# A selective-scan layer with a mixture of eight experts: a reordering of VectorE's work at the layer norm, one split moved from ScalarE to VectorE, a bias transfer and two matmuls moved

### Which function is being tuned?

```python
# x: (4, 1024, 128), float32; 192 inner channels; 8 experts (top 2) and one shared
x_inner, z = split(x @ W_in.T); xc = silu(conv3(x_inner) + conv_b)
dt = softplus(xc @ dt_w.T + dt_b); A_exp = exp(A * dt)
y = cumsum(xc * dt * A_exp, axis=1) * A_exp + xc * Dp       # over 512 tokens or more
x = layernorm(x + (y * silu(z)) @ W_out.T)                  # this is x1
scores = softmax(x @ gate_w.T); top_vals, top_idx = top_k(scores, 2)
combine = sum(one_hot(top_idx, 8) * top_vals[..., None], axis=1)
for k in range(8):
    h = silu(x @ w1[k] + b1[k]) * (x @ w3[k] + b3[k])
    acc += combine[:, k] * (h @ w2[k] + b2[k])
acc += silu(x @ sw1 + sb1) * (x @ sw3 + sb3) @ sw2 + sb2
return layernorm(x + acc)
```

### Which lines change?

VectorE's order at the layer norm is changed: the statistics of chunk 3 and the variances of the second half now come ahead of the scaling of chunk 0, and the scaling of chunk 2 ahead of the scores. The high part of x1's first half is written by VectorE instead of ScalarE, between the scaling of chunk 2 and the scores. The transfer of `b2` is issued ahead of the last two groups of `w13`. The two matmuls that add the second half of x1 to the sum are moved from the biases to the place between the second layers of experts 3 and 4.

```diff
--- before.py
+++ after.py
@@ -196,8 +196,8 @@
             "x1_sums_done", "x1_var_ready", "x1_rstd_ready"))
         x1_squared = sem("x1_squared")
         x1_ready = [sem(f"x1_ready{c}") for c in range(NCH)]
-        x1_turned, x1_high, x1_copied, x1_low = (sem(n) for n in (
-            "x1_turned", "x1_high", "x1_copied", "x1_low"))
+        x1_turned, x1_copied, x1_low = sem("x1_turned"), sem("x1_copied"), sem("x1_low")
+        x1_high = [sem("x1_high0"), sem("x1_high1")]
         scores_scaled, shifted_ready, silu_ready, exp_steps, routing_steps = (sem(n) for n in (
             "scores_scaled", "shifted_ready", "silu_ready", "exp_steps", "routing_steps"))
         weights_split, weights_ready, weights_turned, weights_copied, weights_spread = (sem(n) for n in (
@@ -237,9 +237,9 @@
             sp.dma_start(wout_gate[:], w_out_gate).then_inc(wout_loaded, 16)
             sp.dma_start(group(w13_raw, 0), group(w13, 0)).then_inc(w13_loaded[0], 16)
             sp.dma_start(w2_turned[:], w2).then_inc(w2_loaded, 16)
+            sp.dma_start(b2_turned[:], b2).then_inc(b2_loaded, 16)
             for g in range(1, NG):
                 sp.dma_start(group(w13_raw, g), group(w13, g)).then_inc(w13_loaded[g], 16)
-            sp.dma_start(b2_turned[:], b2).then_inc(b2_loaded, 16)
 
             sp.wait_ge(rows_copied, 1)
             sp.dma_start(weights_dram, weight_rows).then_inc(rows_stored, 16)
@@ -437,7 +437,7 @@
             def early_expert_high(k, i):
                 at = slice(i * HALF, (i + 1) * HALF)
                 pe.wait_ge(w13_low, 1)
-                pe.wait_ge(x1_high, i + 1)
+                pe.wait_ge(x1_high[i], 1)
                 if k == 1:
                     pe.wait_ge(scores_scaled, 1)
                 for a, dst in enumerate((ps_g[k], ps_u[k])):
@@ -485,6 +485,8 @@
                 pe.wait_ge(ident_copied, 1)
                 for i in range(2):
                     pe.matmul(ps_sum[i], b2_hl[:], cT[:, i * HALF:(i + 1) * HALF], start=True, stop=False)
+
+            def add_x1_last():
                 pe.matmul(ps_sum[1], ident_r[:], x1h[:, HALVES[1]], start=False, stop=False)
                 pe.matmul(ps_sum[1], ident_r[:], x1l[:, HALVES[1]], start=False, stop=False)
 
@@ -540,7 +542,10 @@
             expert_1(6)
             expert_1(7)
             expert_1(8)
-            for k in (0, 1, 2, 3, 4, 8):
+            for k in (0, 1, 2, 3):
+                expert_2(k)
+            add_x1_last()
+            for k in (4, 8):
                 expert_2(k)
             for i in range(2):
                 for k in (5, 6, LAST):
@@ -602,10 +607,9 @@
                 out, src = w2_raw[:, blocks.start:blocks.stop], ps.rearrange("p (k d) -> p k d", d=P)
                 act.activation(out, src, ACT.Copy).then_inc(center_copied, 1)
 
-            def high_x1(i):
-                at = slice(i * HALF, (i + 1) * HALF)
-                act.wait_ge(x1_turned, i + 1)
-                act.activation(x1h[:, at], ps_turn[i], ACT.Copy).then_inc(x1_high, 1)
+            def high_x1_last():
+                act.wait_ge(x1_turned, 2)
+                act.activation(x1h[:, HALVES[1]], ps_turn[1], ACT.Copy).then_inc(x1_high[1], 1)
 
             def copy_x1(i):
 
@@ -700,9 +704,8 @@
             x1_inv_std(0)
             norm_x1(1)
             x1_inv_std(1)
-            high_x1(0)
             norm_x1(3)
-            high_x1(1)
+            high_x1_last()
             copy_x1(0)
             act.preload_act_table_set("silu_and_others")
             silu_scores()
@@ -836,9 +839,13 @@
                 dve.wait_ge(x1_rstd_ready, c // 2 + 1)
                 dve.tensor_scalar(r[:, c], ps_out[c][:, 0:P], rstd[:, c:c + 1], None, ALU.mult).then_inc(x1_ready[c], 1)
 
+            def high_x1_first():
+                dve.wait_ge(x1_turned, 1)
+                dve.tensor_copy(x1h[:, HALVES[0]], ps_turn[0]).then_inc(x1_high[0], 1)
+
             def low_x1(i):
                 at = slice(i * HALF, (i + 1) * HALF)
-                dve.wait_ge(x1_high, i + 1)
+                dve.wait_ge(x1_high[i], 1)
                 dve.tensor_tensor(x1l[:, at], ps_turn[i], x1h[:, at].bitcast(F32), ALU.subtract).then_inc(x1_low, 1)
 
             flat = lambda t: t[:].rearrange("p c e -> p (c e)")
@@ -998,11 +1005,12 @@
             x1_stats(0)
             x1_var(0)
             x1_stats(2)
-            norm_x1(0)
             x1_stats(3)
             x1_var(1)
+            norm_x1(0)
+            norm_x1(2)
+            high_x1_first()
             scale_scores(0)
-            norm_x1(2)
             scale_scores(1)
             low_x1(0)
             low_x1(1)
```

### What does the profiler show before the change?

How to read it: one execution, slowest core, us unless ns; L and a number is a source line. 1 busy time by engine, 2 the same in 40 slices (tenths; PEclk the granted TensorE clock), 3 DMA queues, 4 the chain that set the end, 5 groups by cost and what they waited for, 6 DMA issues and landing times.

```text
span 51.8 us, 904 instructions; the slowest of 8 cores (51.1 to 51.8 us)
## 1 busy us (share of the span) xinstructions
PE 46.8 (90%) x286; PEld 37.6 (72%) x286; DVE 37.0 (71%) x88; ACT 35.7 (69%) x61; POOL 29.8 (58%) x49
## 2 busy tenths in 40 slices
PE   3999989999999998799599999999999999999700
PEld 4998544424569987578499978787788998999500
DVE  0000299999949989978678899777798999965900
ACT  4500768899579999977669766926898498592600
POOL 5988977299041199699910029998998059400000
PEclk9999999999999999999999999999999999999985
DMA  0599689997100000000000000003599300000052
GB/s 0 122 312 196 196 253 325 274 276 275 47 6 0 0 13 0 0 0 6 0 6 0 0 0 0 9 3 66 71 228 333 130 0 0 0 0 0 0 140 62
DMA packets 2581, 4.34 MB, mean 84 GB/s; under 512 B 264, under 2 KB 1288, under 8 KB 2576
## 3 DMA queue, kind: packets, MB, share of 16 engines
q1 hardware_dynamic: 2576, 4.28, 29.9%
HBM read 4.00 MB, written 0.28 MB: 83 GB/s over the span
## 4 chain that ended last, share of the span: by engine, by line
PE 71%; ACT 10%; DVE 8%; issue 2%; POOL 1%; ACTq 0%; DVEq 0%
PE psD L267 7%; PE psD L301 6%; PE psZ L260 4%; PE psX L270 4%; PE psX L260 4%; PE psX L261 4%; PE psX L262 4%; PE psZ L262 3%; PE psZ L261 3%; PE psD L261 3%; PE psD L260 3%; PE psD L262 3%; PE psZ L270 3%; PE psD L306 3%; ACT L689 2%
## 5 line engine op out<-in xcount | busy, mean ns | idle before, releaser
L739 DVE SCALAR_TENSOR_TENSOR conv<-psX,lead,conv 128x256 f32<-128x256 f32 (+1 forms) x6 | 3.3, 572 | 6.3 <-ACT conv L558 6.2
L267 PE MATMUL psD<-const-float32-0.0 128*128 128x128 f32 x24 | 5.0, 377 | 0.8 <-PEq L1223 0.8
L267 PEld LDWEIGHTS psD<-const-float32-0.0 128*128 128x128 f32 x24 | 4.5, 284 | 0.7 <-issue 0.7
L558 ACT ACTIVATE conv<-psX,lead 128x256 f32<-128x256 f32 (+1 forms) x3 | 1.9, 630 | 3.5 <-PE psX L270 3.5
L1149 POOL TENSOR_TENSOR h_l<-conv,h_h 128x512 fp32r<-128x512 f32 x3 | 3.9, 1307 | 0.3 <-ACT h_h L673 0.2
L1149 POOL TENSOR_TENSOR h_l<-term,h_h 128x512 fp32r<-128x512 f32 x2 | 2.6, 1305 | 2.1 <-ACT h_h L673 2.1
L1138 POOL TENSOR_TENSOR w_l<-w_raw,w_h 128x768 fp32r<-128x768 f32 x2 | 3.6, 1812 | 0.0
L1125 POOL TENSOR_TENSOR w_l<-w_raw,w_h 128x384 fp32r<-128x384 f32 x3 | 3.1, 1021 | 0.2
L301 PE MATMUL psD<-xconv,wdt_sb 128*128 128x512 f32 x6 | 3.1, 627 | 0.0
L1144 POOL TENSOR_TENSOR b_hl<-b_raw,b_hl 9x128 fp32r<-9x128 f32 x1 | 0.4, 447 | 4.6 <-DVE comb L925 4.6
L270 PE MATMUL psX<-lead 128*128 128x258 f32 x8 | 2.9, 500 | 0.1
(11 more groups left out here) (245 smaller groups left out, 165.1 us busy)
## 6 DMA issues: line engine op xcount, KB each, us to landing
w_raw<-w_dram SPq DMA_DIRECT2D x3, 384.0 KB, 9.8
w_turned<-w_dram SPq DMA_DIRECT2D x1, 576.0 KB, 9.3
ae<-weights_dram SPq DMA_DIRECT2D x2, 256.0 KB, 5.3
xconv<-weights_dram SPq DMA_DIRECT2D x2, 256.0 KB, 6.0
lead<-lead_dram SPq DMA_DIRECT2D x1, 352.0 KB, 2.9
lead<-lead_dram SPq DMA_DIRECT2D x1, 289.0 KB, 4.2
out_dram<-o_tm SPq DMA_DIRECT2D x2, 128.0 KB, 2.1
wdt_sb<-w_dt_dram SPq DMA_DIRECT2D x1, 224.0 KB, 5.4
```

The costliest lines, as they stand in the source:

```text
L267: pe.matmul(dst[:, 0:P], nothing, nothing, start=True, stop=True)
L739: dve.scalar_tensor_tensor(out=to, in0=ps, scalar=const(u, w), in1=to, op0=ALU.mult, op1=ALU.add).then_inc(convolved, 1)
```

### How long did it take before?

| | |
|---|---|
| time, median of 3 runs | 53.83 us (53.71 to 53.92) |
| the profiled execution | 53.63 us, its span 51.8 us on the slowest core |
| spans of the 8 cores | 51.1 to 51.8 us |
| TensorE (PE) busy | 46.8 us, 90% |
| VectorE (DVE) busy | 37.0 us, 71% |
| ScalarE (ACT) busy | 35.7 us, 69% |
| GpSimd (POOL) busy | 29.8 us, 58% |
| share of TensorE in the chain that ended last | 71% |
| granted TensorE clock, mean by core | 1.000 on seven cores, 0.983 on one |

### Did it help?

About level: a run takes 0.35% less time than it did.

The changed kernel takes 53.62 us against 53.88 us of the kernel before, medians of 22 runs each; the ratio is 0.9965, with a 95% interval of 0.9951 to 0.9980. By the ratio that is about 0.19 us less (0.11 to 0.26); the two medians lie 0.26 us apart.

A forecast was written before the change was run, and what follows sets the result against it. From the routing on, TensorE was taken to share the pace with VectorE and ScalarE. VectorE's 0.81 - 0.40 - 0.17 left 0.24 us; 53.83 - 0.25 gave about 53.57 us, between 53.3 and 53.9.

The forecast's parts named there:

- by itself gives little: Two adding matmuls moved: little gain alone, as expert 4's wait ends by GpSimd's low part, which hangs on VectorE.
- What it took the move to give back ahead of expert 4: TensorE: the two moved matmuls take 0.24 us ahead of expert 4's second layer, filling a wait there.
- VectorE's sum: VectorE, x1 stage: 0.81 us of waits less 0.40 copy and 0.17 new waits; routing and first gate 0.24 us earlier.
- the three waits of VectorE at the layer norm: VectorE, x1 stage: idle times of 0.30, 0.18 and 0.33 us, most of which go with chunk 3's statistics sooner.
- 0.17 of new waits: VectorE: estimated 0.17 us of added waits, for the second reciprocal root and for the first transposes.
- the 0.37 us that the prediction itself named for chunk 3's statistics: VectorE, layer norm: the statistics of chunk 3 come some 0.37 us sooner, removing most of the x1 stage's waits.
- From the gate to the SiLUs: Gates, SiLUs, weighings and splits hand over up to expert 4's low part; earlier routing moves the end if TensorE keeps up.
- The first expert matmul: TensorE: the first expert matmul should start about 0.1 us sooner.
- The copy's move to VectorE: VectorE gets the 128x256 copy, put at 0.40 us by the same-shape subtraction at 0.42, counted against its saved waits.
- b2's earlier transfer: Transfer of b2: counted as nothing, because its matmul follows the one before without a gap.
- The way to slower: VectorE's late copy delays first expert matmuls, scores and low parts; routing slips 0.2 us, time 54.05 us; chance of slower 0.09.

### Why the forecast of the time held, and which of its steps did not

The forecast was 53.57 us, 0.25 us less than before, between 53.3 and 53.9, with a chance of 0.48 for a gain over 0.5% and 0.43 for a change within it; the second came. Its terms give 0.24, and 53.83 less 0.25 is 53.58, slips of 0.01 that change nothing. Measured were 53.62 us against 53.88, a ratio of 0.9965, about 0.19 us; in the traces the stretch from the first statistics of x1 to the last output fell from 26.19 to 25.96 us on the median core, 0.23 us.

**The main cause.** Two parts of the change pay little alone and 0.23 us together. VectorE's routing starts 0.37 us sooner, because chunk 3's statistics and the second variances no longer stand behind the scaling of chunk 0; and TensorE reaches expert 5 0.26 us sooner, because the two matmuls that add x1 were moved into a wait ahead of expert 4's second layer. With VectorE's order and copy alone the end came 0.06 us sooner: ScalarE's SiLU of expert 6 waited 0.29 us for TensorE, against 0.17 before. With the matmuls' move alone it came 0.06 us sooner as well: TensorE waited 0.33 to 0.39 us by core for VectorE's weighing of expert 1, against 0.20 to 0.22 in the changed kernel. Together they gave 0.23 us, about twice the 0.12 of their sum. These are readings of the traces, one profiled execution of each kernel; the device times (ratio 0.9960 with the order alone, 0.9991 with the matmuls' move alone, with intervals of 0.9925 to 0.9995 and 0.9962 to 1.0021) are too coarse to show it, and the first by itself would fit the order alone carrying the whole gain. The prediction had this: the move "by itself gives little", "but it lets TensorE keep up with the earlier VectorE". What it took the move to give back ahead of expert 4, 0.24 us, was a wait of 0.19.

**VectorE's sum: the right term, too small.** The prediction took the three waits of VectorE at the layer norm, 0.81 us, less a copy of 0.40 and 0.17 of new waits, 0.24 us. Measured were 0.37 at the first maximum and 0.38 at the first gate. The scaling of chunk 2 alone starts 0.38 us sooner (1.84 instead of 2.22 us from the first statistics), and from there to the first maximum it is 1.70 us in both kernels: the copy took just the room of waits that were there. What was mis-sized is the net of waits and copy, 0.14 us too small; the 0.37 us that the prediction itself named for chunk 3's statistics was the whole gain.

**From the gate to the SiLUs: the step that failed.** The prediction had the end move with the routing and so passed VectorE's gain on in full. Of the 0.38 us only 0.22 reached ScalarE's SiLU of expert 4 (10.14 to 9.92). ScalarE's SiLU of expert 3, which had waited 0.79 us for VectorE's gate, now waits 0.58 us for TensorE's product of expert 3. TensorE could not be sooner there, as its first expert matmul did not move; when the copy on ScalarE let that matmul come 0.04 us sooner, this SiLU came 0.04 us sooner with it, though the gate stayed. The two misses, 0.14 us too little gain on VectorE and 0.16 us of loss at the hand-over that was not counted, nearly cancel. That the sum of 0.25 comes so near 0.23 is luck.

**The first expert matmul: missed.** It was to come 0.1 us sooner, and came at 2.88 us from the first statistics in both kernels. Before it followed the transposes of the second half, now it follows VectorE's copy: that starts 2.31 us from the first statistics, takes 0.42, and the matmul starts 0.15 us after its end. The copy cannot be sooner, since it needs the transposes of the first half, and these start 0.34 us later than before (1.86 instead of 1.52 us from the first statistics): they wait for the scaling of chunk 0, which the new order puts behind the statistics and variances of the second half. The prediction gave no working for its 0.1 us. With the copy on ScalarE (0.38 us) it came at 2.84, and the end 0.03 us sooner than in the changed kernel, which shows that TensorE's start now counts nearly one to one.

**The copy's move to VectorE** is no part of the gain, measured against a copy on ScalarE behind its scaling of chunk 3. The prediction counted it as a cost to VectorE; in the trace it cost neither the routing nor the gate anything, and TensorE 0.04 us. The copy in its old place, ahead of that scaling, was not run with the new order.

**b2's earlier transfer.** The prediction counted it as nothing, because on the one core that was read b2's matmul follows the one before without a gap. On other cores of the same execution TensorE waited for b2, on core 0 for 0.91 us, and that core's first statistics came 0.48 us late. With b2 late 12 of 32 profiled cores started the centering matmuls late, with b2 sooner 0 of 16. Eleven of the twelve lost nothing by it, and with b2's transfer put late again in the changed kernel the time was 0.9954 (0.9920 to 0.9989) of the kernel before's, against 0.9965. Whether b2 takes anything off the median stays open; it is too small for these runs.

**The way to slower** was a late copy behind which scores and low parts queue, with routing 0.2 us late. The queueing is there (the scores now come behind the copy), but all of it found room in waits.

The Trainium skill, in "Perfetto Trace Analysis", section "Identifying the Most-Contended Engine", warns that TensorE's matmul busy share does not measure how close it is to its roofline, and wants MFU and the busy share of weight loads used in its place. In this case neither share told of the change: matmuls were busy 90% of the span before and after, and weight loads 72%, while the end moved by 0.23 us; how near the roofline is, no run here shows. The section "Optimization Strategy" of the same page says that the most contended engine can change over a kernel's regimes, and that one should find the gaps on it and what releases them. The traces agree: the SiLU of expert 3 changed its releaser from VectorE (0.79 us) to TensorE (0.58 us), already with VectorE's order and copy alone.

### What carries over to other kernels?

Where two engines hand work to each other at several places, and each of them is nearly late at the next one, a change that relieves one of them alone shows little of its worth: ask of each saved stretch which second wait ends within the same few tenths, and shorten both. When a gain is followed downstream, check at each hand-over whether the other input is as early; here 0.16 of 0.38 us were lost between VectorE's gate and ScalarE's SiLUs, which TensorE held. When an order of work is changed, follow what moves back as well as what moves forward. Read a transfer that lands near its use on all cores, not on one.

### What did the runs show of the hardware?

The same copy of 128x256 from PSUM took 0.42 us on VectorE and 0.38 us on ScalarE, and both started 2.31 us from the first statistics.

The cores repeat each other's compute closely when it is counted from a compute event: the first gate comes at 7.09 to 7.11 us from the first statistics on the 8 cores of the changed kernel, the end at 25.94 to 25.98, while the start of that stretch spreads over 1.22 us (22.49 to 23.71). The end is not always so close: it spreads over 0.13 us before, and over 0.31 with VectorE's order and copy alone, by one core. The medians of two kernels that differ only ahead of that stretch, the changed one with b2 sooner and with b2 late, agree to 0.01 us. So medians over the cores show differences of some 0.05 us that device times of 10 to 12 runs, with intervals 0.6 to 0.9% wide, cannot show.

b2, 64 KB, took 8.1 to 9.7 us to land on the cores of the kernel before, where it was issued last, and 8.5 to 9.5 us after, issued 1.1 to 2.0 us sooner (at 4.0 instead of 5.1 to 6.0 us of the span). Issue and landing together, it was there at 14.1 to 15.6 us before and at 12.5 to 13.5 us after. The Trainium skill, in "DMA: Bandwidth & Descriptors", section "Queues, rings and completion order", says that each DMA engine consumes a queue's descriptors in ring order; that agrees with these landings, which moved with b2's place in the order of issue.
